# The first feed-forward of a decoder kernel: side work shared out anew among its four units, and each unit's down product issued in two halves

## The chip, the cores and the metric

The program runs on the 8 cores of one Trainium2 chip. Each core works alone on one half of the query positions of one of four batches; no core waits for another. A time is the device time in microseconds (us) of the slowest core. TensorE is called PE here, VectorE DVE, ScalarE ACT, GpSimd POOL and SyncE (which issues all DMAs) SP.

## The reference, cut to what matters

Two decoder layers. The change touches the stage of layer 0's feed-forward, and two pieces of side work that are done during it for later stages:

```python
def _L0_ffn_ref(x, w_gate, w_up, w_down):      # x: [4, 512, 512], inner width 2048
    h = silu(x @ w_gate) * (x @ w_up)
    h = _sparsify_2to4(h)                      # of each 4 neighbours the 2 largest |h| stay
    return h @ w_down

def _weight_quant(w):                          # layer 1's feed-forward, w1 w2 w3 of 1408 x 512
    scale = 1.0 / clip(mean(abs(w)), 1e-5)
    return clip(round(w * scale), -1.0, 1.0) / scale
# layer 1's scan needs softplus(dt) and u * softplus(dt), [512 channels, 512 positions]
```

## The kernel before

`stage_ffn0` holds the transposed, normalised tokens `ffn_xt` (512 positions) in SBUF. The inner width of 2048 is cut into four **units** `c` (`C0` = 4) of four **pieces** `j` (`M0` = 4) of 128 rows; piece `n = 4c + j`. The four pieces of a unit hold the four neighbours among which the 2-of-4 choice is made, so the choice needs a whole unit. Every product is written as three fp32r matmuls (`mm3`: high times high, high times low, low times high), so each weight has a high part made by ACT (`gu_hi`, `d_hi`) and a low part made by POOL (`lo_part`, line 112: the full value minus the high part).

Each engine runs its own program in order, and semaphores tie them together. There is no planner: the order is what the loops write.

- **PE**: for each piece 24 matmuls, 12 into a gate bank `ffn_g` and 12 into an up bank `ffn_u`. There are two banks of each, so piece n waits until `silu` and the multiply of piece n-2 are done. After the four pieces of unit c come the 48 matmuls of `down(c-1)` into four banks `ffn_o`, one for each tile of 128 tokens; after unit 3 come `down(2)` and `down(3)`. `down(c)` waits for `h_lo(c)` and for the low parts of its weights, and signals `down` at its end.
- **ACT**: per piece `gu_hi(n+2)`, `d_hi(n)`, then `silu` of the gate bank (into `ffn_sg`), then the scaling of 0 to 2 chunks of the ternary weights (lines 1042 and 1048). `h_abs` stands at the head of a unit and `h_hi` in front of the `silu` of its third piece. From unit 2 on `d_hi` waits for `down(c-2)`, whose weight buffer it fills; `h_hi(c)` waits for `down(c-1)`, since `ffn_hh` is one buffer.
- **DVE**: per piece the multiply `h` = silu times up (line 1207, one operand in PSUM). Ahead of the multiplies of unit c's first two pieces it does the choice for unit c-1: `compare` and `rank_a` (lines 1123, 1132) before the first, `rank_b` and `select` (lines 1139, 1146) before the second; `h_lo` comes after the third. The side work is `softplus(ct, part)` (lines 1162 to 1174, six operations on 128x512 for each of four channel tiles, one tile in each unit) and the clipping `ternary(q)` of the weight chunks (line 1189).
- **POOL**: per piece `gu_lo(n+2)` and the low part of the down weights (called `wd_lo(n)` below), and after a unit's last piece the four operations of `scan_inputs(c)` (lines 981 to 988).
- **SP**: the loads of weights and ternary chunks and the stores of the finished chunks, in one queue.

`BESIDE` says how many ternary chunks go with each piece: two with each of the four pieces of unit 0, then fewer.

Of the kernel before, what the change touches and what calls it, by code (L numbers as in the profile page):

```python
# [863 lines left out]
def stage_ffn0(nc, g):  # L864
    with ExitStack() as ctx:
# [3 lines left out]
                         "t_load0 t_load1 t_load2 t_load3 ones t_tot t_mean t_mrec t_scaled t_step t_quant t_store0 t_store1 t_store2 t_store3")  # L869
# [8 lines left out]
        series = sb("ffn0_series", [P, NT])  # L878
# [42 lines left out]
        with nc.Block() as block:
# [50 lines left out]
            def _(pool):  # L972
# [4 lines left out]
                def scan_inputs(ct):  # L977

                    dt, u = g.dt[:, ct], g.u[:, ct]
# [12 lines left out]
                for n in range(NPIECE):  # L992
# [5 lines left out]
                    if j == M - 1:  # L998
                        scan_inputs(c)
# [10 lines left out]
            def _(act):  # L1010
# [27 lines left out]
                def scaled(q):  # L1038
# [9 lines left out]
                    act.activation(tq[:, q % NT_BUF], traw[:, q % NT_BUF], ACT.Identity, bias=magic[:, 1:2]).then_inc(s["t_step"], 1)  # L1048
# [61 lines left out]
            def _(dve):  # L1110
# [1269 lines left out]
```

## Time and profile before

| | us |
|---|---|
| runs before, median of 2 | 716.6 (714.22 and 718.99) |
| the profiled execution, its own time | 710.72 |
| its span on the slowest core (core 5) | 708.9 |
| spans of the other cores | 702.8 to 707.9 |
| this stage on core 5, first gate matmul to last down matmul | 158.12 to 316.12 |
| matmuls in the stage | 16 pieces x 24 and 4 down products x 48 |

The 1.8 us between time and span lie around the program. Over the whole span PE is busy 84%, DVE 72%, ACT 57% and POOL 55%; the stage of the change is a good fifth of the span, and nothing of what follows it begins before its end, so a microsecond won or lost here is one of the whole.

### The profile page before, as it was taken

The page shows a single profiled execution, that of the slowest core. Times are in us where ns is not written, and L with a number is a line of the kernel's source. Part 1 is how long each engine was busy: PE and PEld are TensorE (multiplying, and loading weights), DVE is VectorE, ACT ScalarE, POOL GpSimd, SP SyncE. Part 2 cuts the span into 40 slices and gives each one's busy share as a digit, 9 for nine tenths or more (in the row PEclk, how much of TensorE's full clock was granted, in tenths as well). Part 3 has the DMA queues.
Part 4 walks back from the last instruction along what each step waited for, and adds up shares of the span by engine and source line. Part 5 has one row for each costly group of instructions (what it writes and reads, how often), then busy time and mean ns, then how long its engine had stood idle before and what let it go on. Part 6 is the DMA issues. An engine that isn't in the chain of part 4 may idle for free. (4 is left out here: it accounts for less than half of the span.)

```text
span 708.9 us, 8117 instructions; the slowest of 8 cores (702.8 to 708.9 us)
## 1 busy us (share of the span) xinstructions
PE 592.7 (84%) x2573; PEld 434.0 (61%) x2573; DVE 508.4 (72%) x782; ACT 406.4 (57%) x713; POOL 388.5 (55%) x358
## 2 busy tenths in 40 slices
PE   1876897769939999988795979999999999999365
PEld 0655663328737777766474857767676868776132
DVE  2587658543599989875484877878788878784665
ACT  3465643568937474633375565767666675666212
POOL 2135563003876566412076777697979697765700
PEclk9997999778969999999897999999999999999769
DMA  8722352317854563501644535342434434330070
GB/s 236 236 65 62 98 174 81 102 54 218 244 170 136 196 196 107 137 21 49 123 97 55 101 68 101 68 100 46 108 52 77 91 52 68 54 52 1 0 245 30
DMA packets 33434, 73.88 MB, mean 104 GB/s; under 512 B 5696, under 2 KB 11072, under 8 KB 32752
## 3 DMA queue, kind: packets, MB, share of 16 engines
q1 hardware_dynamic: 33392, 73.37, 41.1%
q8 instruction: 21, 0.34, 0.2%
q14 instruction: 21, 0.17, 0.1%
HBM read 62.41 MB, written 4.92 MB: 95 GB/s over the span
## 5 line engine op out<-in xcount | busy, mean ns | idle before, releaser
L1738 DVE TENSOR_TENSOR_SCAN scan_state<-scan_da,scan_state 128x512 f32<-128x512 f32 x64 | 102.6, 1605 | 7.7 <-ACT scan_da L1609 4.5
L1539 POOL TENSOR_TENSOR scan_state<-scan_u,scan_rows_b 128x512 f32<-128x512 f32 x64 | 100.5, 1570 | 0.0
L1566 POOL TENSOR_TENSOR scan_state<-scan_state,scan_rows_c 128x256 f32<-128x256 f32 x64 | 54.1, 845 | 68.9 <-DVE scan_state L1738 68.9
L1898 PE MATMUL pair_o<-hidden,pair_v 128*128 128x256 f32 x256 | 64.2, 396 | 6.7 <-DVE X L1733 6.7
L1720 DVE TENSOR_REDUCE pair_nmax<-pair_s 128x1 f32<-128x512 f32 x64 | 43.8, 684 | 36.2 <-PE pair_s L1874 36.1
L112 POOL TENSOR_TENSOR ffn_wgu<-down_raw,ffn_wgu 128x1024 fp32r<-128x1024 f32 x14 | 37.8, 2697 | 56.9 <-ACT ffn_wgu L1015 56.9
L1898 PEld LDWEIGHTS pair_o<-hidden,pair_v 128*128 128x128 f32 x256 | 50.1, 198 | 17.1 <-issue 9.3
L1651 ACT COPY hidden<-pair_t 128x512 f32<-128x512 f32 x64 | 37.5, 585 | 34.5 <-PE pair_t L1929 34.3
L1568 POOL TENSOR_TENSOR scan_y<-scan_y,scan_state 128x256 f32<-128x256 f32 x64 | 51.0, 796 | 5.0
L1882 PE MATMUL pair_o<-soft_ln,pair_ot 128*128 128x512 f32 x112 | 52.6, 592 | 0.0
L1609 ACT ACTIVATE scan_da<-scan_dt,scan_a_all 128x512 f32<-128x512 f32 x64 | 46.6, 729 | 1.1 <-DVE scan_state L1738 1.1
L1613 ACT ACTIVATE hidden<-pair_s,pair_nmax 128x512 f32<-128x512 f32 x64 | 44.0, 688 | 3.8 <-DVE pair_nmax L1720 3.6
L1929 PEld LDWEIGHTS pair_t<-ident,hidden 128*128 128x128 f32 x256 | 32.0, 142 | 18.8 <-issue 15.5
L106 PE MATMUL pair_s<-pair_kn,pair_qn 128*128 128x512 f32 x64 | 30.9, 483 | 13.1 <-DVE pair_qn L1715 11.2
L106 PE MATMUL ffn_g<-ffn_xt,ffn_wgu 128*128 128x512 f32 x64 | 27.7, 432 | 15.1 <-DVE hidden L1207 13.7
L1929 PE MATMUL pair_t<-ident,hidden 128*128 128x128 f32 x256 | 38.5, 273 | 0.0
L1727 DVE TENSOR_SCALAR hidden<-hidden,pair_prec 128x512 f32<-128x512 f32 x32 | 30.2, 943 | 1.1
L1123 DVE TENSOR_TENSOR ffn_ge<-ffn_abs 128x512 bf16<-128x512 f32 (+4 forms) x15 | 28.0, 1922 | 3.8 <-ACT ffn_abs L1029 3.8
L112 POOL TENSOR_TENSOR ffn_wd<-ffn_draw,ffn_wd 128x512 fp32r<-128x512 f32 x16 | 26.0, 1626 | 8.2 <-ACT ffn_wd L1022 8.2
L1882 PEld LDWEIGHTS pair_o<-soft_ln,pair_ot 128*128 128x128 f32 x112 | 21.1, 189 | 15.4 <-issue 13.4
L106 PE MATMUL ffn_o<-ffn_wd,ffn_hh 128*128 128x512 f32 x64 | 25.7, 402 | 2.6 <-DVE ffn_hh L112 2.5
L707 PE MATMUL att_tp<-ident,att_xn 128*128 128x128 f32 x64 | 11.2, 312 | 19.7 <-ACT att_xn L306 17.3
(342 smaller groups left out, 1753.1 us busy)
## 6 DMA issues: line engine op xcount, KB each, us to landing
ternary_abs<-in_ffn_w SPq DMA_DIRECT2D x24, 352.0 KB, 3.6
ternary_raw<-in_ffn_w SPq DMA_DIRECT2D x24, 352.0 KB, 4.5
down_raw<-in_ffn_w SPq DMA_DIRECT2D x16, 512.0 KB, 5.7
wq_dram<-ternary_quant SPq DMA_DIRECT2D x24, 176.0 KB, 4.0
wq<-wq_dram SPq DMA_DIRECT2D x3, 1408.0 KB, 13.0
ffn_draw<-in_ffn_w SPq DMA_DIRECT2D x16, 256.0 KB, 3.7
scan_rows_b<-bc_dram SPq DMA_DIRECT2D x16, 256.0 KB, 5.5
pair_qr<-pair_qr_hi SPq DMA_DIRECT2D x32, 128.0 KB, 2.3
```

The costliest lines, as they stand in the source:

```text
L106: pe.matmul(out, a[0], b[0], start=start, stop=False)
L112: return engine.tensor_tensor(out, full, hi.bitcast(F32), ALU.subtract)
L1539: pool.tensor_tensor(st[:, m % 3], g.u[:, ct], rows_b[:, n % NROW], ALU.mult).then_inc(s["dbu"], 1)
L1566: pool.tensor_tensor(own, own, rows_c[:, n % NROW], ALU.mult).then_inc(s["z"], 1)
L1568: pool.tensor_tensor(g.y[:, ct], g.y[:, ct], own, ALU.add).then_inc(s["y"], 1)
L1609: act.activation(da[:, n % 2], g.dt[:, n % CT], ACT.Exp, scale=a_all[:, n % CT, n // CT:n // CT + 1]).then_inc(s["da"], 1)
L1613: act.activation(pr_[:, q], sc[q % 2][:], ACT.Exp, bias=nmax[:, q:q + 1], accum_out=psum_[:, q:q + 1]).then_inc(s["exp"], 1)
L1720: dve.tensor_reduce(nmax[:, q:q + 1], sc[q % 2][:], AX_X, ALU.max, negate=True).then_inc(s["nmax"], 1)
L1738: dve.tensor_tensor_scan(st[:, n % 3], da[:, n % 2], st[:, n % 3], 0.0, ALU.mult, ALU.add).then_inc(s["scan"], 1)
L1882: last = pe.matmul(out[:], ot[:, slot(r, u), cols], g.wo1[:, r % 2, u * D:(u + 1) * D], start=u == 0, stop=u == U - 1)
L1898: done = pe.matmul(ob[0][:, cols], v[:, k, u * DV:(u + 1) * DV], pt[:, k, cols], start=k == 0, stop=k == NP - 1)
L1929: turned = pe.transpose(tb[q % 2][:, k * P:(k + 1) * P], pr_[:, q, k * P:(k + 1) * P], g.ident[:])
```

## The change

Five edits, all in `stage_ffn0`. On DVE the choice for unit 0 now follows the multiplies of unit 1's first two pieces; for later units it stays ahead of them. `softplus` goes by the table `SOFT`: two channel tiles in unit 0, one each in units 1 and 2, none in unit 3, with two buffers for the series (the second is the idle `latent_kr_in`). `scan_inputs` goes by the table `INPUTS`, after pieces 2, 6, 10 and 14 rather than 3, 7, 11 and 15. The eight ternary chunks of unit 0 lose their second ACT operation, and DVE does two operations on each in place of one. On PE `down(c)` is cut by token tiles: the lower half stands where the whole stood, the upper half behind the following unit's first piece.

```diff
+        OWN = sum(BESIDE[:M])
+        SOFT = {0: ((0, 0), (0, 1)), 1: ((0, 2),), 2: ((1, 0), (1, 1)), 3: ((1, 2),),
+                5: ((2, 0),), 6: ((2, 1),), 7: ((2, 2),), 9: ((3, 0),), 10: ((3, 1),), 11: ((3, 2),)}
+        INPUTS = {2: 0, 6: 1, 10: 2, 14: 3}
...
-                    if j == M - 1:
-                        scan_inputs(c)
+                    if n in INPUTS:
+                        scan_inputs(INPUTS[n])
...
+                    if q < OWN:
+                        return
                     act.wait_ge(s["t_scaled"], q + 1)
...
+                    if q < OWN:
+                        dve.wait_ge(s["t_scaled"], q + 1)
+                        if q >= NT_BUF:
+                            dve.wait_ge(t_store[q % NT_BUF], 16 * (q // NT_BUF))
+                        dve.tensor_scalar(out, traw[:, q % NT_BUF], MAGIC, -1.0, ALU.subtract, ALU.max).then_inc(s["t_step"], 1)
+                        dve.wait_ge(s["t_step"], q + 1)
+                        dve.tensor_scalar(out, out, 1.0, None, ALU.min).then_inc(s["t_quant"], 1)
+                        return
...
-                        if c:
+                        if c >= 2:
                             for step in beside[j]:
                                 step(c - 1)
...
                         dve.tensor_tensor(h[:, c % 2, j], sg[:, j % 2], up[j % 2][:], ALU.mult).then_inc(s["h"], 1)
+                        if c == 1:
+                            for step in beside[j]:
+                                step(0)
                         if c and j == 2:
                             h_lo(c - 1)
-                        softplus(c, j)
+                        for ct, part in SOFT.get(M * c + j, ()):
+                            softplus(ct, part)
...
+                        if c >= 2 and j == 0:
+                            down(c - 2, HIGH)
                     if c == 1:
                         pe.wait_ge(s["t_mean"], 1)
                     if c:
-                        down(c - 1)
+                        down(c - 1, LOW)
+                down(C0 - 2, HIGH)
                 down(C0 - 1)
```

On DVE, from the multiply of piece 0 to that of piece 1: before (`L1207` is the multiply, `ffn_series` the softplus, `ternary_quant` the clipping),

```order
L1207 TENSOR_TENSOR hidden<-ffn_sg,ffn_u 128x512
L1162 TENSOR_SCALAR ffn_series<-soft_t 128x512
L1164 TENSOR_TENSOR ffn_series<-ffn_series,soft_t 128x512
L1189 TENSOR_SCALAR ternary_quant<-ternary_quant 128x704 x2
L1207 TENSOR_TENSOR hidden<-ffn_sg,ffn_u 128x512
```

and the same stretch now:

```order
L1225 TENSOR_TENSOR hidden<-ffn_sg,ffn_u 128x512
L1171 TENSOR_SCALAR ffn_series<-soft_t 128x512
L1173 TENSOR_TENSOR ffn_series<-ffn_series,soft_t 128x512
L1177 SCALAR_TENSOR_TENSOR ffn_series<-ffn_series,soft_t 128x512 x2
L1201 TENSOR_SCALAR ternary_quant<-ternary_raw 128x704
L1203 TENSOR_SCALAR ternary_quant<-ternary_quant 128x704
L1201 TENSOR_SCALAR ternary_quant<-ternary_raw 128x704
L1203 TENSOR_SCALAR ternary_quant<-ternary_quant 128x704
L1225 TENSOR_TENSOR hidden<-ffn_sg,ffn_u 128x512
```

Four side operations between the two multiplies have become eight.

On DVE at the head of unit 1, from the multiply of piece 3: before,

```order
L1207 TENSOR_TENSOR hidden<-ffn_sg,ffn_u 128x512
L1189 TENSOR_SCALAR ternary_quant<-ternary_quant 128x704 x2
L1123 TENSOR_TENSOR ffn_ge<-ffn_abs 128x1536
L1123 TENSOR_TENSOR ffn_ge<-ffn_abs 128x1024
L1123 TENSOR_TENSOR ffn_ge<-ffn_abs 128x512
L1132 TENSOR_TENSOR ffn_rank<-ffn_ge 128x512 x4
L1207 TENSOR_TENSOR hidden<-ffn_sg,ffn_u 128x512
```

and now, where the first row is again the multiply of piece 3:

```order
L1225 TENSOR_TENSOR hidden<-ffn_sg,ffn_u 128x512
L1181 TENSOR_TENSOR latent_kr_in<-latent_kr_in,soft_ln 128x512
L1183 SCALAR_TENSOR_TENSOR latent_kr_in<-soft_t,latent_kr_in 128x512
L1201 TENSOR_SCALAR ternary_quant<-ternary_raw 128x704
L1203 TENSOR_SCALAR ternary_quant<-ternary_quant 128x704
L1201 TENSOR_SCALAR ternary_quant<-ternary_raw 128x704
L1203 TENSOR_SCALAR ternary_quant<-ternary_quant 128x704
L1225 TENSOR_TENSOR hidden<-ffn_sg,ffn_u 128x512
L1132 TENSOR_TENSOR ffn_ge<-ffn_abs 128x1536
L1132 TENSOR_TENSOR ffn_ge<-ffn_abs 128x1024
L1132 TENSOR_TENSOR ffn_ge<-ffn_abs 128x512
L1141 TENSOR_TENSOR ffn_rank<-ffn_ge 128x512 x4
```

The multiply of piece 4 has moved from behind the seven choice operations to ahead of them.

On PE in the middle of what was `down(0)`; here the buffer numbers are kept (`ffn0_o2` and `ffn0_o3` are the banks of the upper token tiles, `ffn0_g0` and `ffn0_u0` those of piece 8). Before,

```order
L106 MATMUL ffn0_o3<-ffn0_wd,ffn0_hh 128x512
L107 MATMUL ffn0_o3<-ffn0_wd,ffn0_hh 128x512
L108 MATMUL ffn0_o3<-ffn0_wd,ffn0_hh 128x512
L106 MATMUL ffn0_g0<-ffn0_xt,ffn0_wgu 128x512
L107 MATMUL ffn0_g0<-ffn0_xt,ffn0_wgu 128x512
L108 MATMUL ffn0_g0<-ffn0_xt,ffn0_wgu 128x512
```

and at the same six positions now:

```order
L106 MATMUL ffn0_u0<-ffn0_xt,ffn0_wgu 128x512
L107 MATMUL ffn0_u0<-ffn0_xt,ffn0_wgu 128x512
L108 MATMUL ffn0_u0<-ffn0_xt,ffn0_wgu 128x512
L106 MATMUL ffn0_o2<-ffn0_wd,ffn0_hh 128x512
L107 MATMUL ffn0_o2<-ffn0_wd,ffn0_hh 128x512
L108 MATMUL ffn0_o2<-ffn0_wd,ffn0_hh 128x512
```

Piece 8 now ends where the upper half of `down(0)` begins; the count of matmuls is the same.

## Rows read from the trace of the kernel before

**Rows 1.** Busy time of each engine in stretches of the stage; (x) counts instructions.

```profile
core 5: us, PE busy (x) PEld busy (x) DVE busy (x) ACT busy (x) POOL busy (x), PEclk, DMA share, GB/s
158.00:192.00 34.00, 33.88 (x134) 27.35 (x135) 14.68 (x23) 30.94 (x34) 18.34 (x11) 0.91 0.76 232
192.00:227.00 35.00, 23.39 (x89) 18.29 (x88) 33.75 (x30) 18.95 (x23) 24.29 (x13) 0.80 0.51 156
```

**Rows 2.** Who PE waited for from 158 to 332: total, times, longest.

```profile
PE ffn_g L106 <- DVE hidden L1207: 13.7, 4, 11.3
PE ffn_o L106 <- DVE ffn_hh L112: 2.5, 1, 2.5
```

**Rows 3.** PE in order of time: start, duration, line, tile; in brackets idle before.

```profile
205.88 0.76 PE L106 MATMUL ffn_g<-ffn_xt,ffn_wgu 128*128 128x512 f32 x1 [11.32 <-DVE hidden L1207]
206.44 0.63 PE L107 MATMUL ffn_g<-ffn_xt,ffn_wgu 128*128 128x512 f32 x1
...
211.56 0.55 PE L107 MATMUL ffn_u<-ffn_xt,ffn_wgu 128*128 128x512 f32 x1
...
220.38 0.40 PE L106 MATMUL ffn_o<-ffn_wd,ffn_hh 128*128 128x512 f32 x1
...
231.31 0.40 PE L106 MATMUL ffn_g<-ffn_xt,ffn_wgu 128*128 128x512 f32 x1
...
289.56 0.39 PE L106 MATMUL ffn_o<-ffn_wd,ffn_hh 128*128 128x512 f32 x1
```

**Rows 4.** DVE in order of time: two softplus operations of piece 1.

```profile
175.55 3.08 DVE L1168 SCALAR_TENSOR_TENSOR ffn_series<-ffn_series,soft_t 128x512 f32<-128x512 f32 x2
```

**Rows 5.** POOL in order of time, over the same microseconds.

```profile
173.98 2.40 POOL L112 TENSOR_TENSOR ffn_wgu<-down_raw,ffn_wgu 128x1024 fp32r<-128x1024 f32 x1 [3.21 <-ACT ffn_wgu L1015]
176.34 1.75 POOL L112 TENSOR_TENSOR ffn_wd<-ffn_draw,ffn_wd 128x512 fp32r<-128x512 f32 x1
```

**Rows 6.** DVE's side operations where POOL is idle; the last by source line.

```profile
238.34 0.42 DVE L1162 TENSOR_SCALAR ffn_series<-soft_t 128x512 f32<-128x512 f32 x1
251.46 0.34 DVE L1189 TENSOR_SCALAR ternary_quant<-ternary_quant 128x704 bf16<-128x704 bf16 x1
283.68 1.41 DVE L1168 SCALAR_TENSOR_TENSOR ffn_series<-ffn_series,soft_t 128x512 f32<-128x512 f32 x2
L2130 DVE TENSOR_SCALAR ffn_hq<-ffn_h x2: 895/895/895, 693.0 to 699.2; 128x1408 bf16<-128x1408 f32 x2
```

**Rows 7.** DVE in unit 1, from the first comparison to `h_lo(0)`.

```profile
192.79 6.71 DVE L1123 TENSOR_TENSOR ffn_ge<-ffn_abs 128x1536 bf16<-128x1536 f32 x3 [1.46 <-ACT ffn_abs L1029]
199.54 5.59 DVE L1132 TENSOR_TENSOR ffn_rank<-ffn_ge 128x512 bf16<-128x512 bf16 x4
...
217.05 2.28 DVE L112 TENSOR_TENSOR ffn_hh<-hidden,ffn_hh 128x2048 fp32r<-128x2048 f32 x1
```

**Rows 8.** POOL's operations in unit 0: low parts, then `scan_inputs(0)`.

```profile
167.12 2.39 POOL L112 TENSOR_TENSOR ffn_wgu<-down_raw,ffn_wgu 128x1024 fp32r<-128x1024 f32 x1 [22.36 <-ACT ffn_wgu L1015]
169.47 1.30 POOL L112 TENSOR_TENSOR ffn_wd<-ffn_draw,ffn_wd 128x512 fp32r<-128x512 f32 x1
...
189.15 1.39 POOL L981 TENSOR_TENSOR scan_dt<-scan_dt,soft_ln 128x512 f32<-128x512 f32 x1
190.52 1.06 POOL L982 TENSOR_SCALAR scan_u<-scan_u,started 128x256 f32<-128x256 f32 x1
```

**Rows 9.** ACT: `silu(4)` and `d_hi(8)`.

```profile
194.12 0.58 ACT L1086 ACTIVATE ffn_sg<-ffn_g 128x512 f32<-128x512 f32 x1
...
231.56 0.62 ACT L1022 CAST ffn_wd<-ffn_draw 128x512 fp32r<-128x512 f32 x1 [2.88 <-PE ffn_o L108]
```

**Rows 10.** DVE: multiply of piece 0, `h_lo(1)`, `h_lo(2)`.

```profile
169.43 0.69 DVE L1207 TENSOR_TENSOR hidden<-ffn_sg,ffn_u 128x512 f32<-128x512 f32 x1 [9.75 <-ACT ffn_sg L1086]
...
252.31 2.29 DVE L112 TENSOR_TENSOR ffn_hh<-hidden,ffn_hh 128x2048 fp32r<-128x2048 f32 x1
...
286.23 2.29 DVE L112 TENSOR_TENSOR ffn_hh<-hidden,ffn_hh 128x2048 fp32r<-128x2048 f32 x1
```

More of the change, by code:

```diff
@@ L868, in stage_ffn0 @@
                          "z_load norm xt xt_in d_ps d_in ln_stats ln_var eps rstd ln_out kr gb a_exp consts r_load "
-                         "t_load0 t_load1 t_load2 t_load3 ones t_tot t_mean t_mrec t_scaled t_step t_quant t_store0 t_store1 t_store2 t_store3")
+                         "t_load0 t_load1 t_load2 t_load3 ones t_tot t_mean t_mrec t_scaled t_less t_step t_quant t_store0 t_store1 t_store2 t_store3")
         M = M0
@@ L877, in stage_ffn0 @@
         xt = g.xt
-        series = sb("ffn0_series", [P, NT])
+        series_of = (sb("ffn0_series", [P, NT])[:], g.kr_in[:].rearrange("p t a d -> p (t a d)"))
         sg = sb("ffn0_sg", [P, 2, NT])
@@ L1046, in scaled @@
                         act.wait_ge(t_store[q % NT_BUF], 16 * (q // NT_BUF))
-                    act.activation(tq[:, q % NT_BUF], traw[:, q % NT_BUF], ACT.Identity, bias=magic[:, 1:2]).then_inc(s["t_step"], 1)
+                    act.activation(tq[:, q % NT_BUF], traw[:, q % NT_BUF], ACT.Identity, bias=magic[:, 1:2]).then_inc(s["t_less"], 1)
                 def normalise(t):
@@ L1154, in softplus @@
                 def softplus(ct, part):
-                    t, steps = g.soft_t[:, ct], 6 * ct
+                    t, steps, series = g.soft_t[:, ct], 6 * ct, series_of[ct % 2]
                     if part == 0:
@@ L1167, in softplus @@
                             dve.wait_ge(s["soft"], steps + n)
-                            dve.scalar_tensor_tensor(out=series[:], in0=series[:], scalar=term, in1=t, op0=ALU.add, op1=ALU.mult).then_inc(s["soft"], 1)
+                            dve.scalar_tensor_tensor(out=series, in0=series, scalar=term, in1=t, op0=ALU.add, op1=ALU.mult).then_inc(s["soft"], 1)
                     elif part == 2:
@@ L1171, in softplus @@
                         dve.wait_ge(s["ln"], 1)
-                        dve.tensor_tensor(series[:], series[:], g.soft_ln[:, ct], ALU.subtract).then_inc(s["soft"], 1)
+                        dve.tensor_tensor(series, series, g.soft_ln[:, ct], ALU.subtract).then_inc(s["soft"], 1)
                         dve.wait_ge(s["soft"], steps + 5)
-                        dve.scalar_tensor_tensor(out=series[:], in0=t, scalar=SMALL, in1=series[:], op0=ALU.is_lt, op1=ALU.mult).then_inc(s["soft"], 1)
+                        dve.scalar_tensor_tensor(out=series, in0=t, scalar=SMALL, in1=series, op0=ALU.is_lt, op1=ALU.mult).then_inc(s["soft"], 1)
                 def means():
@@ L1246, in key @@
                     dve.tensor_copy(out[:, 1], out[:, 0]).then_inc(s["kr"], 1)
+                dve.wait_ge(s["dt"], CT)
                 for t in range(NP):
@@ L1267, in _, with down @@
             def _(pe):
-                def down(c):
-                    pe.wait_ge(s["h_lo"], c + 1)
-                    pe.wait_ge(s["wd_lo"], M * c + M)
-                    for t in range(NP):
+                def down(c, tiles=range(NP)):
+                    if tiles[0] == 0:
+                        pe.wait_ge(s["h_lo"], c + 1)
+                        pe.wait_ge(s["wd_lo"], M * c + M)
+                    for t in tiles:
                         if c == C0 - 1 and t == NP // 2:
@@ L1278, in down @@
                             last.then_inc(s["o_ps"], 1)
-                    if c < C0 - 1:
+                    if c < C0 - 1 and tiles[-1] == NP - 1:
                         last.then_inc(s["down"], 1)
+                LOW, HIGH = range(NP // 2), range(NP // 2, NP)
                 pe.wait_ge(s["ones"], 1)
```

14 lines of the change are left out of this document (7 added, 7 removed).

## The prediction

> **What bounds the kernel now.** I read the busy time by stretch first, then who PE waited for, then PE, DVE and POOL side by side. In unit 0 PE is busy throughout, ACT nearly so (30.94 of 34 us), DVE 14.68 and POOL 18.34 [rows 1]. In the next 35 us this turns: DVE is busy 33.75 us and PE 23.39. PE's waits in the stage are one of 11.3 us, three small ones that come to 2.4 us, and one of 2.5 us at the tail [rows 2]. The long one stands before piece 6, which needs the multiply of piece 4; that multiply stood behind `compare` and `rank_a`, which took 6.71 and 5.59 us [rows 3, 7]. After it matmuls start 0.43 us apart where a later down product has 0.228 (48 matmuls from 220.38 to 231.31) [rows 3]; the 12 steps from 206.44 to 211.56 and the two before them are at the lower of the two clock levels (1.2 GHz), and cost 14 x 0.2 = 2.8 us. So at most 13.7 + 2.8 + 2.5 = 19 us are there to win, 2.7%. At the warm pace a piece is 24 x 0.23 = 5.5 us and half a down product the same.
>
> **DVE and POOL take turns.** The two softplus operations at 175.55 take 3.08 us together; where POOL is idle the same pair takes 1.41 [rows 4, 6]. POOL's 2.40 us operation ends at 176.38; if the first waits for that and then runs 0.7, it ends at 177.1; POOL's next one was issued at 176.34, takes 1.75 rather than 1.30, and ends at 178.09; the second then runs 0.6 and ends at 178.6, which is what the row says [rows 4, 5, 8]. So one waits for the whole of the other's operation, in turns. Seven choice operations took 12.3 us in this way while POOL was never idle. The multiply `h` is different: with an operand in PSUM it takes 0.69 us with POOL at work beside it from 169.47 on [rows 8, 10]. What matters for the change is therefore not DVE's idle time alone but the sum of both engines' work.
>
> **Unit 0, on the path: compare(0) starts 8.5 us later.** From the multiply of piece 0 (169.43) on, DVE has now: four multiplies of 0.6 = 2.4; two softplus tiles, each 0.42 + 5 x 0.70 = 3.9, so 7.8; for eight ternary chunks one clip of 0.34 and one first step. The trace has no such step; nearest is a scalar operation from f32 to bf16 over twice the width, 895 ns, so half of it, 0.45 to 0.5 [rows 6]. That is 8 x 0.82 = 6.5. In turns with POOL: 14.3 us. POOL has, up to the low part of piece 3: four `wd_lo` of 1.30, three `gu_lo` of 2.4, and `scan_inputs(0)`, which was last and now stands behind piece 2: 1.39 + 1.06 and two more of the first one's size, 1.3 each without waits, 5.0 [rows 8]. Sum 17.4. If nothing overlaps, 169.4 + 14.3 + 17.4 = 201.1 (the multiplies run beside POOL), and after the multiply of piece 4 compare(0) begins at 201.7, against 192.79 before [rows 7]. The other bound is perfect overlap: DVE's own 16.7 us end before piece 3 does, and then the multiply of piece 4 decides, after `silu(4)` (194.12 + 0.58): compare(0) at 195.5, +2.7. I take +8.5, close to the full sum, since in the choice operations the two engines did serialise almost fully. ACT loses 8 x 0.88 us of work here; it gains nothing, as ACT waits for DVE's multiplies and chunks. PE falls behind in this unit too, but it has room until down(0).
>
> The Trainium skill (SBUF — State Buffer, "Who interferes with whom") puts it as a lock: a vector operation in a two-port mode, or with two SBUF inputs, and a GpSimd operation exclude each other for the whole instruction. The trace agrees (3.08 us for a pair worth 1.41). By that rule the eight new first steps escape the lock if they aren't in such a mode, and compare(0) would slip by up to 8 x 0.45 = 3.6 us less; 895 ns for 1408 elements is 0.64 ns each, where the multiply needs 0.69 us for 512, so I count them as locked.
>
> **From compare(0) to down(0): +7.0 us in all.** Before, this chain ran from 192.79 to the end of `h_lo(0)`, 219.33: 26.5 us [rows 7]. Now the multiply of piece 4 is ahead of it (-0.6), softplus(1, 0) and (1, 1) are gone (0.42 + 3 x 0.70 = -2.5), softplus(2, 0) is in (+1.1), and POOL has `scan_inputs(1)` in it (+5.0) but no longer `gu_lo(6)` and the last step of `scan_inputs(0)` (-2.4, -1.3). Net -0.7. So `h_lo(0)` ends at 219.33 + 8.5 - 0.7 = 227.1 and down(0) begins at 227.4, against 220.38 [rows 3]. The 11.3 us stall before piece 6 is gone, but pieces 6 and 7 aren't what releases the next unit; the stall reappears before down(0).
>
> **Unit 2: +4.3 us.** PE has by then been idle for some 10 us, as it was before piece 6 in the old order, and down(0) starts at the low clock: +2.8, now on the path. The split brings no time: `silu(8)` stands behind `d_hi(8)` on ACT, and `d_hi(8)` waits for the whole of down(0), as the 2.88 us before 231.56 show [rows 9]. The upper half ends when the whole plus piece 8 did before, so `silu(8)` comes no earlier; its 0.6 us predecessor, once done beside piece 8, is now in front of it: +0.6. Softplus no longer lies behind the multiply of piece 8: -1.1. `scan_inputs(2)`, once beside the next compare, now falls before `h_lo(1)`: between 0 and its 5.0 us, I take half, +2.5. Slack before: `h_lo(1)` ended at 254.60 and down(1) began at 255.4, less 0.3 for the handover: -0.5. Sum +4.3.
>
> **Unit 3: +1.2 us.** The same terms without the clock: +0.6 - 1.1 + 2.5, less a slack of 0.8 (`h_lo(2)` ended at 288.52, down(2) began at 289.56 [rows 3, 10]).
>
> **The tail: 0.** `scan_inputs(3)` no longer slows the last comparisons, but `h_hi(3)` waits for down(2) in any case, since `ffn_hh` is one buffer; freed comparisons only wait longer there, and the 2.5 us of [rows 2] stay.
>
> Total 7.0 + 4.3 + 1.2 = +12.5 us. The profiled execution of 710.72 would take 723.2; it lies 5.9 below the median of the runs shown. On the median, 716.6 + 12.5 = **729.1 us**, +1.7%. A measurement tells about 2% from no change, 14.3 us; the forecast lies just inside.
>
> **The rivals.**
> 1. *The lag compounds* (slower still). Late multiplies in unit 0 delay ACT, so `gu_hi(6)` and POOL's low parts come late and units 2 and 3 take all 5.0 us of `scan_inputs`: +8.5 on the start of down(0), 6.8 and 3.7 in the units, and a second clock loss of 1.6: +20.6, 737. For it: each of DVE's many short operations can meet a POOL operation of 2.4 us. Against it: the total work per unit from unit 2 on falls slightly.
> 2. *Unit 0 has room* (about the same). If POOL's gaps (its idle 15.7 of 34 us [rows 1]) take in DVE's new work, compare(0) begins at 195.5 and down(0) at 219.33 + 2.7 - 0.7 + 0.3 = 221.6, +1.2. With 2.8 for the clock and half the unit terms, about +5, 722.
> 3. *The stall before piece 6 goes and doesn't come back* (faster). It needs the chain from compare(0) to `h_lo(0)` to shrink from 26.5 us to 16, so that pieces 6 and 7 run unbroken and down(0) starts at 206: 11.3 + 2.8 = 14.1 less, and with the three small waits (2.4) -16.5, 700. For it: the chain less POOL's 13.7 us of low parts and scan work is only 12 us, so it decides whether POOL's work falls into the chain's own waits for ACT. Against it: in the old order it did not. At half effect it gives -8, 709.
>
> By the rule of the lock rivals 2 and 3 need luck in the phases, since one engine's work always adds to the other's.
>
> **How the numbers follow.** Forecast (+9 to +17, or 726 to 734) 0.50; rival 1 (+17 to +24) 0.20; rival 2 (-2 to +9) 0.20; rival 3 (below -2) 0.10, half of it beyond -2%. The range leaves out rival 3 and the upper third of rival 1: 715 to 738. Slower by over 2% (+14.3) are rival 1 and half of the forecast's case: 0.45. Faster by over 2%: 0.05. Within 2%: 0.50.
>
> **What the profile after would show.** compare(0) starting near 201; DVE busy nearly all of 170 to 227; PE waiting not 11 us before piece 6 but about 10 before the first `ffn_o` of down(0), at the low clock after it; ACT's `d_hi(8)` waiting for PE through piece 8 and the upper half; `silu(8)` right behind. If instead down(0) starts before 222, the unit 0 term is wrong; if `h_lo(1)` keeps its 2.3 us and down(1) follows piece 11 at once, the unit 2 term is. The prediction falls altogether if DVE and POOL operations overlap more freely than in the rows read.

## The result, and the profile after

| | before | after |
|---|---|---|
| median, us | 716.43 (10 runs) | 729.59 (11 runs, 725.94 to 736.22) |
| profiled execution, its own time | 710.72 | 730.7 |
| spans of the cores | 702.8 to 708.9 | 710.8 to 728.9 |

The ratio of after to before is **1.0228**, with an interval of 1.0173 to 1.0282: 2.3% slower, where it stays open whether by more or by less than 2%. Ratios compare executions in the faster of the two states of such a program alone, and of the profiled executions only e2's is a slow one. The medians differ by 13.2 us; the ratio would make it 16.3. The forecast was +12.5 us and 729.1.

The page of after shows core 0, which enters the stage late (its first `ffn_wgu` low part on DVE starts at 163.66; on the eight cores 154.5 to 163.7, before 155.0 to 159.6). That spread comes from ahead of the stage, and it is why I compare stretches and not clock times. The first window of [rows 1], and one of 38 us where [rows 1] has 35, for core 0:

```profile
core 0: us, PE busy (x) PEld busy (x) DVE busy (x) ACT busy (x) POOL busy (x), PEclk, DMA share, GB/s
158.00:192.00 34.00, 22.71 (x77) 17.25 (x76) 17.56 (x21) 21.54 (x24) 14.32 (x8) 0.69 0.43 131
192.00:230.00 38.00, 32.99 (x120) 26.56 (x119) 36.58 (x40) 14.81 (x18) 26.00 (x14) 0.78 0.62 201
```

In the second window DVE is busy 36.58 of 38 us, as it was 33.75 of 35 before. Who PE waited for from 158 to 345, which answers to [rows 2]:

```profile
PE ffn_g L106 <- DVE hidden L1225: 13.2, 5, 5.9
PE ffn_o L106 <- issue: 8.8, 1, 8.8
PE ffn_o L106 <- DVE ffn_hh L112: 2.5, 1, 2.5
```

The 11.3 us wait before piece 6 is gone. In its place stand five waits of 13.2 us in all before pieces, and one of 8.8 us before the first `ffn_o` of down(0) (5.2 to 8.8 us on the eight cores). The view names no releaser for it (`issue`), but that matmul starts 0.1 us after the end of `h_lo(0)` at 235.33. PE in order of time there (start, duration; answers to [rows 3]):

```profile
235.43 0.77 PE L106 MATMUL ffn_o<-ffn_wd,ffn_hh 128*128 128x512 f32 x1 [8.78 <-issue]
236.00 0.63 PE L107 MATMUL ffn_o<-ffn_wd,ffn_hh 128*128 128x512 f32 x1
...
238.98 0.63 PE L108 MATMUL ffn_o<-ffn_wd,ffn_hh 128*128 128x512 f32 x1
239.41 0.47 PE L106 MATMUL ffn_o<-ffn_wd,ffn_hh 128*128 128x512 f32 x1
...
249.68 0.43 PE L106 MATMUL ffn_o<-ffn_wd,ffn_hh 128*128 128x512 f32 x1
```

Nine steps are 0.43 us apart, the lower clock level (1.2 GHz) after the idle 8.8 us, as foreseen; on the eight cores they are 6 to 12, where the forecast had 14. 249.68 is the upper half, behind piece 8.

DVE of the same core, from the multiply of piece 0 to `h_lo(0)` (answers to [rows 4, 7, 10]):

```profile
178.28 0.69 DVE L1225 TENSOR_TENSOR hidden<-ffn_sg,ffn_u 128x512 f32<-128x512 f32 x1 [11.78 <-ACT ffn_sg L1095]
...
187.97 1.58 DVE L1201 TENSOR_SCALAR ternary_quant<-ternary_raw 128x704 bf16<-128x704 f32 x1
...
192.71 0.52 DVE L1201 TENSOR_SCALAR ternary_quant<-ternary_raw 128x704 bf16<-128x704 f32 x1
...
198.19 4.52 DVE L1177 SCALAR_TENSOR_TENSOR latent_kr_in<-latent_kr_in,soft_t 128x512 f32<-128x512 f32 x2
...
208.87 0.69 DVE L1225 TENSOR_TENSOR hidden<-ffn_sg,ffn_u 128x512 f32<-128x512 f32 x1 [0.97 <-ACT ffn_sg L1095]
209.47 7.45 DVE L1132 TENSOR_TENSOR ffn_ge<-ffn_abs 128x1536 bf16<-128x1536 f32 x3
216.95 2.40 DVE L1141 TENSOR_TENSOR ffn_rank<-ffn_ge 128x512 bf16<-128x512 bf16 x4
...
233.05 2.28 DVE L112 TENSOR_TENSOR ffn_hh<-hidden,ffn_hh 128x2048 fp32r<-128x2048 f32 x1
```

and POOL beside it (answers to [rows 5, 8]):

```profile
187.81 1.36 POOL L112 TENSOR_TENSOR ffn_wd<-ffn_draw,ffn_wd 128x512 fp32r<-128x512 f32 x1
...
198.09 2.38 POOL L112 TENSOR_TENSOR ffn_wgu<-down_raw,ffn_wgu 128x1024 fp32r<-128x1024 f32 x1 [2.35 <-ACT ffn_wgu L1022]
200.41 1.75 POOL L112 TENSOR_TENSOR ffn_wd<-ffn_draw,ffn_wd 128x512 fp32r<-128x512 f32 x1
```

The softplus pair at 198.19 is the turn-taking of [rows 4, 5] once more: the first of the two waits out POOL's 2.38 us (200.47), POOL's next waits for it, and the second waits for that one (202.16) and ends at 202.7; 4.52 us for work of 1.41. The new first ternary step takes 0.52 us alone and 1.58 where POOL had begun its operation 0.16 us earlier (187.81).

ACT waits for late loads in the same stretch, which is another possible cause:

```profile
191.62 0.97 ACT L1049 ACTIVATE ternary_raw<-ternary_raw,ternary_magic,ternary_mrec 128x704 f32<-128x704 f32 x1 [5.31 <-DMA ternary_raw<-in_ffn_w]
```

They don't set the pace here: DVE is idle for some 1.5 us in all of the 31.2 us between the multiply of piece 0 and compare(0), so what makes compare(0) late is what DVE does or sits out in turns.

ACT at piece 8, where [rows 9] had `d_hi(8)` alone:

```profile
255.76 0.62 ACT L1029 CAST ffn_wd<-ffn_draw 128x512 fp32r<-128x512 f32 x1 [12.21 <-PE ffn_o L108]
256.29 0.59 ACT L1095 ACTIVATE ffn_sg<-ffn_g 128x512 f32<-128x512 f32 x1
```

`d_hi(8)` waits through piece 8 and the upper half (12.21 us on PE), and `silu(8)` stands right behind it.

**The stage by stretches.** The start of the first `ffn_wgu` low part, of the multiplies 0, 8 and 12 and of `compare(0)`, and the ends of `h_lo`, read from DVE's rows on each core; the table gives the median over the eight cores, in us (so the stretches need not add up to the stage exactly). "Tail" is from the end of `h_lo(2)` to the end of the last `ffn_hh` operation.

| | mult. 0 to compare(0) | to h_lo(0) | to mult. 8 | to h_lo(1) | to mult. 12 | to h_lo(2) | tail | stage |
|---|---|---|---|---|---|---|---|---|
| before | 22.1 | 27.2 | 18.4 | 16.9 | 18.3 | 15.6 | 22.0 | 153.6 |
| after | 31.2 | 25.8 | 21.1 | 19.4 | 19.4 | 17.0 | 21.7 | 168.3 |
| e1 down(c) whole | 31.3 | 25.7 | 20.8 | 17.6 | 18.0 | 15.4 | 21.8 | 163.0 |
| e2 scan late | 30.2 | 24.9 | 21.0 | 17.8 | 20.6 | 15.6 | 22.0 | 165.2 |
| e3 scan and softplus as before | 26.3 | 25.3 | 19.7 | 17.8 | 21.5 | 15.6 | 22.0 | 161.0 |
| e4 d_hi behind silu | 30.7 | 25.6 | 14.4 | 22.9 | 16.9 | 17.8 | 21.7 | 163.8 |
| e5 ternary step on ACT | 28.6 | 24.2 | 19.7 | 19.4 | 18.9 | 17.0 | 21.7 | 162.0 |
| e6 choice order alone | 25.2 | 25.2 | 17.5 | 16.8 | 18.3 | 15.6 | 22.2 | 153.4 |
| e7 scan left out | 29.0 | 22.4 | 19.7 | 17.8 | 20.5 | 15.7 | 22.0 | 160.1 |
| e8 PSUM operands and tables | 23.2 | 23.0 | 18.6 | 16.9 | 18.3 | 15.6 | 22.0 | 151.2 |
| e9 PSUM operands alone | 23.8 | 23.2 | 18.4 | 16.8 | 18.2 | 15.6 | 22.0 | 151.3 |
| e10 tables alone | 22.7 | 25.4 | 19.5 | 16.8 | 18.0 | 15.6 | 22.0 | 153.5 |
| e11 as e9 | 23.9 | 23.3 | 18.4 | 16.8 | 18.3 | 15.6 | 22.0 | 151.9 |
| e12 as e8 | 23.0 | 22.4 | 19.9 | 16.8 | 18.2 | 15.7 | 22.0 | 150.7 |

The stage has grown by 14.7 us; on single cores it is 152.8 to 154.0 before and 165.8 to 171.8 after, so no core's stage is near the other's. It isn't the granted clock of core 0 either: core 6, whose granted clock over its span is 0.938, has the same 31.3 us from multiply 0 to compare(0).

The column "to mult. 8" does depend on the granted clock. After, core 0 and core 6 over 13 us each of it:

```profile
core 0: us, PE busy (x) PEld busy (x) DVE busy (x) ACT busy (x) POOL busy (x), PEclk, DMA share, GB/s
242.00:255.00 13.00, 13.00 (x52) 10.77 (x52) 7.62 (x9) 1.55 (x2) 3.02 (x1) 0.85 0.57 172
core 6: us, PE busy (x) PEld busy (x) DVE busy (x) ACT busy (x) POOL busy (x), PEclk, DMA share, GB/s
228.00:241.00 13.00, 13.00 (x58) 10.61 (x57) 7.95 (x10) 1.88 (x2) 3.04 (x1) 1.00 0.54 170
```

Cores 1, 4 and 5 of after are like core 0 (0.81), and these four have 21.6 us in this column; the others have the full 1.00 and 20.5 us, as all cores of before have the full one. So about a microsecond in this column can be the clock's and not the edit's.

**The same by the starts of the down products**, which are the bounds that the prediction adds up by (PE's rows, median over the cores, us):

| | mult. 0 to down(0) | to down(1) | to down(2) | to the end |
|---|---|---|---|---|
| before | 50.3 | 35.1 | 34.0 | 21.0 |
| after | 56.9 | 41.9 | 35.7 | 20.9 |
| difference, and forecast | +6.6, +7.0 | +6.8, +4.3 | +1.7, +1.2 | 0, 0 |
| e1 | 57.1 | 38.3 | 34.0 | 21.0 |
| e2 | 54.9 | 42.3 | 34.6 | 21.0 |
| e6 | 50.3 | 35.2 | 34.0 | 21.1 |
| e7 | 51.4 | 40.0 | 34.6 | 21.0 |
| e8, e12 | 48.3, 47.3 | 35.1, 35.1 | 34.0, 34.0 | 21.0, 21.0 |
| e9, e11 | 48.0, 48.4 | 35.1, 35.1 | 34.0, 34.0 | 21.0, 21.0 |
| e10 | 49.0 | 35.8 | 34.0 | 21.0 |

### The profile page after: what moved, and what is told of

The parts are those of the page before. It is cut to its first block and busy times, and to the rows that moved or that the text cites. A ratio compares the mean times of both kernels' runs of the same rounds, so it can differ in the third digit from the quotient of the medians.

```text
span 728.9 us, 8116 instructions; the slowest of 8 cores (710.8 to 728.9 us)
## 1 busy us (share of the span) xinstructions
PE 609.6 (84%) x2571; PEld 445.3 (61%) x2573; DVE 522.4 (72%) x790; ACT 400.1 (55%) x705; POOL 386.8 (53%) x358
## 5 line engine op out<-in xcount | busy, mean ns | idle before, releaser
L1767 DVE TENSOR_TENSOR_SCAN scan_state<-scan_da,scan_state 128x512 f32<-128x512 f32 x64 | 104.5, 1635 | 7.7 <-ACT scan_da L1638 4.6
L106 PE MATMUL ffn_g<-ffn_xt,ffn_wgu 128*128 128x512 f32 x64 | 29.6, 462 | 14.5 <-DVE hidden L1225 13.2
L106 PE MATMUL pair_s<-pair_kn,pair_qn 128*128 128x512 f32 x64 | 31.2, 488 | 9.7 <-DVE pair_qn L1744 7.8
L1225 DVE TENSOR_TENSOR hidden<-ffn_sg,ffn_u 128x512 f32<-128x512 f32 x16 | 10.9, 680 | 29.0 <-ACT ffn_sg L1095 29.0
L1756 DVE TENSOR_SCALAR hidden<-hidden,pair_prec 128x512 f32<-128x512 f32 x32 | 30.2, 945 | 1.1
L1911 PEld LDWEIGHTS pair_o<-soft_ln,pair_ot 128*128 128x128 f32 x112 | 21.1, 189 | 15.4 <-issue 13.4
L707 PE MATMUL att_tp<-ident,att_xn 128*128 128x128 f32 x64 | 11.2, 312 | 21.3 <-ACT att_xn L306 18.9
## 6 DMA issues: line engine op xcount, KB each, us to landing
wq<-wq_dram SPq DMA_DIRECT2D x3, 1408.0 KB, 11.3
```

The lines of the kernel that those rows point to most:

```text
L106: pe.matmul(out, a[0], b[0], start=start, stop=False)
L1767: dve.tensor_tensor_scan(st[:, n % 3], da[:, n % 2], st[:, n % 3], 0.0, ALU.mult, ALU.add).then_inc(s["scan"], 1)
L1911: last = pe.matmul(out[:], ot[:, slot(r, u), cols], g.wo1[:, r % 2, u * D:(u + 1) * D], start=u == 0, stop=u == U - 1)
```

## The experiments

Theory: the added DVE work in turns with POOL delays compare(0), the chain behind it keeps its length, and the units' multiplies come later. Rivals: POOL's `scan_inputs` does most of it; the split is free; the choice order is what counts. e1 to e5 and e7 start from the kernel after, the others from the kernel before. Each ratio is to the kernel before, timed beside it. The intervals of e1 to e4 all overlap that of the change itself (1.0173 to 1.0282), so for these the stretches of the traces decide, not the times.

**e1, down(c) whole again.**

```diff
-                        if c >= 2 and j == 0:
-                            down(c - 2, HIGH)
...
-                        down(c - 1, LOW)
-                down(C0 - 2, HIGH)
+                        down(c - 1)
```

> The changed kernel with down(c) whole again behind piece 4c+7; all else as changed. Measure: the stage on each core, from DVE's first low part of the gate weights to the end of its last h_lo, median of the eight cores: 153.6 us before, 168.4 changed (spans differ by several us for what lies ahead of the stage, the stage does not). Theory 1 (DVE and POOL take turns, and the side work was put where both are full): the split costs only d_hi in front of silu, 0.6 us in each of two units, and what the phases make of it; 1 to 4 us come back, stage 164.5 to 167.5, compare(0) unmoved. Theory 2 (the split is the loss, because silu(8) and silu(12) wait for the upper half): 10 us or more come back, stage 158 or less.

Measured: 1.0119 (1.0012 to 1.0225), stage 163.0, so 5.3 us come back, between the ranges of the two theories, where my step for the split had 0.6 in each of two units. Nothing changes up to `h_lo(0)`, little to multiply 8 (0.3; 0.6 between the cores of full granted clock), and then 1.8, 1.4 and 1.6 us. By the down products it is 3.6 us in unit 2 and 1.7 in unit 3. ACT on core 3:

```profile
240.80 0.62 ACT L1029 CAST ffn_wd<-ffn_draw 128x512 fp32r<-128x512 f32 x1 [5.42 <-PE ffn_o L108]
246.34 0.60 ACT L1095 ACTIVATE ffn_sg<-ffn_g 128x512 f32<-128x512 f32 x1 [4.91 <-PE ffn_u L108]
```

With the whole product ahead of piece 8, `d_hi(8)` is done 4.9 us before `silu(8)` is due. With the halves, `d_hi(8)` comes only just ahead of multiply 8, and the POOL operation that it releases and ACT's next weight parts fall behind it, into the stretch to `h_lo(1)`. The start of the next product is late as well. When that product could start and when it did, after, core 6 (DVE's `h_lo(1)`):

```profile
258.81 2.80 DVE L112 TENSOR_TENSOR ffn_hh<-hidden,ffn_hh 128x2048 fp32r<-128x2048 f32 x1
```

and PE over the same time:

```profile
255.37 0.76 PE L106 MATMUL ffn_g<-ffn_xt,ffn_wgu 128*128 128x512 f32 x1 [3.24 <-DVE hidden L1225]
255.94 0.63 PE L107 MATMUL ffn_g<-ffn_xt,ffn_wgu 128*128 128x512 f32 x1
...
260.20 0.63 PE L108 MATMUL ffn_g<-ffn_xt,ffn_wgu 128*128 128x512 f32 x1
...
263.63 0.40 PE L106 MATMUL ffn_o<-ffn_wd,ffn_hh 128*128 128x512 f32 x1
```

PE waits 3.24 us before piece 11, then runs its gate half at the lower clock, 0.43 us a step, so down(1) starts at 263.63, 2.0 us after `h_lo(1)` ended (261.6). Over the cores this delay is 0.1 to 2.1 us, median 1.5; in e1 the delay is 0.1 to 0.2 us, and the wait before piece 11 is 1.5 to 1.6 us on seven cores, with no step at the lower clock behind it, and absent on one. The delay goes with the clock and not with the wait alone: seven cores of after have this wait of 3.2 us, and behind it four have 13 such steps, two have 8 and one, core 7, has none; there down(1) starts 0.1 us after `h_lo(1)`.

**e2, scan_inputs after pieces 3, 7, 11 and 15 again; e3, softplus one tile a unit again as well.**

```diff
-        SOFT = {0: ((0, 0), (0, 1)), 1: ((0, 2),), 2: ((1, 0), (1, 1)), 3: ((1, 2),),
-                5: ((2, 0),), 6: ((2, 1),), 7: ((2, 2),), 9: ((3, 0),), 10: ((3, 1),), 11: ((3, 2),)}
-        INPUTS = {2: 0, 6: 1, 10: 2, 14: 3}
+        SOFT = {M * ct + part: ((ct, part),) for ct in range(CT) for part in range(3)}     # e3 alone
+        INPUTS = {3: 0, 7: 1, 11: 2, 15: 3}                                                # e2 and e3
```

> The changed kernel with POOL's scan_inputs back behind pieces 3, 7, 11 and 15; softplus, ternary chunks, choice order and split as changed. Theory 1: 5 us of POOL's work leave unit 0's pieces (they fall into the comparisons instead) and 5 us leave the stretch ahead of each h_lo; stage 159 to 162 (8 us back), compare(0) some 3 to 5 us earlier after the multiply of piece 0 than the 31.2 us now. Theory 3 (DVE's own added work is the loss and POOL is no part of it): stage within 1 us of 168.4, compare(0) unmoved.

> The changed kernel with both tables as before: one softplus tile in each unit, scan_inputs behind each unit's last piece. Left of the change: ternary chunks on DVE, choice order, split. Theory 1: unit 0 loses 3.9 us of DVE's locked work besides; stage 156 to 159 (about 11 us back). Theory 2 (the split): stage stays above 163. Theory 3: 3.9 us back at most, 164 or more.

Measured: e2 1.0111 (0.9958 to 1.0265), stage 165.2; e3 1.0139 (1.0041 to 1.0237), stage 161.0. Both stages are longer than theory 1 had them (159 to 162, and 156 to 159). In unit 0 the scan work was worth 1.0 us, not its 5.0; from e2 to e3 the extra softplus tile gives back 3.9 us there (30.2 to 26.3), the full 3.9 that I had put on it without turns. In unit 2 the scan term is 1.6 us from multiply 8 to `h_lo(1)`, in unit 3 1.4, though e2 loses 1.2 again before multiply 12: from down(0) to down(1) it is no shorter than the change (42.3 for 41.9 us).

**e4, d_hi behind silu in the first piece of units 2 and 3.**

```diff
-                        d_hi(n)
+                        if c < 2 or j:
+                            d_hi(n)
...
+                        if c >= 2 and j == 0:
+                            d_hi(n)
```

> The changed kernel with one move on ACT: in the first piece of units 2 and 3 d_hi comes behind silu in place of ahead of it, so silu(8) and silu(12) no longer wait for the upper half of the down product two units back. If the reading of the split in the prediction holds (the wait in d_hi takes away what the split could give), DVE's idle 7 us before the multiply of piece 8 and 1 to 4 us before that of piece 12 go, and 4 to 8 us come back, stage 160 to 164. If those waits are covered by work that is the bound anyway, the stage stays at 168.

Measured: 1.0122 (0.9992 to 1.0252), stage 163.8, 4.5 us back. ACT on core 3:

```profile
242.76 0.60 ACT L1096 ACTIVATE ffn_sg<-ffn_g 128x512 f32<-128x512 f32 x1 [5.90 <-PE ffn_u L108]
249.12 0.62 ACT L1029 CAST ffn_wd<-ffn_draw 128x512 fp32r<-128x512 f32 x1 [5.76 <-PE ffn_o L108]
```

`silu(8)` no longer waits for the upper half, and multiply 8 comes 6.7 us earlier after `h_lo(0)` (6.1 between cores of full granted clock); 3.5 of these are lost again before `h_lo(1)`, since piece 9's operations wait behind the same `d_hi(8)`. So with this order on ACT 4.5 of the 5.3 us that the split costs come back, and the split is still no better than the whole product (163.0).

**e5, the second ternary step on ACT again.** `OWN = 0` in place of `OWN = sum(BESIDE[:M])`.

> The changed kernel with the eight ternary chunks of unit 0 as before (two ACT operations, one DVE operation each); tables, choice order and split as changed. Stretches are medians of the eight cores: from the multiply of piece 0 to compare(0) 31.2 us now, 22.1 before. The prediction put 8 x 0.48 = 3.8 us of the slip down to these chunks. If DVE's locked work in unit 0 is what makes it late: that stretch 26.5 to 28, stage 163 to 165. If ACT's load in unit 0 matters instead (it was 91% busy there and gets 7 us back), the stretch grows or stays.

Measured: 1.0130 (1.0094 to 1.0166), stage 162.0, 6.3 us back, 2.6 of them up to compare(0) (28.6, just above the range), 1.6 up to `h_lo(0)` and 1.4 before multiply 8 (0.8 between cores of full granted clock). Eight operations of 0.52 us alone are 4.2 us.

**e6, the kernel before with the choice order alone.**

```diff
-                        if c:
+                        if c >= 2:
                             for step in beside[j]:
                                 step(c - 1)
...
+                        if c == 1:
+                            for step in beside[j]:
+                                step(0)
```

> The kernel before with one edit of the change alone: in unit 1 the multiplies of pieces 4 and 5 ahead of the choice for unit 0. PE's 11.3 us wait before piece 6 goes. Theory 1: the chain from compare(0) to h_lo(0) (27.2 us) is what releases down(0); it starts 2.5 us later, behind silu(4), and loses one multiply; PE waits before down(0) instead. Stage 152.5 to 155.5, the time of before within 0.5%. Rival 3 of the prediction (the wait before piece 6 goes and doesn't come back): stage 140 to 146, 1.5% faster or more.

Measured: 1.0001 (0.9965 to 1.0036), stage 153.4 (152.2 to 155.7 on six cores; 162.0 and 161.3 on cores 4 and 5, whose granted clock over the span is 0.907 and 0.900). PE's waits on core 2:

```profile
PE ffn_g L106 <- DVE hidden L1207: 10.3, 3, 8.2
PE ffn_o L106 <- DVE ffn_hh L112: 4.2, 2, 2.4
```

Its DVE, where multiply 4 now precedes the comparisons:

```profile
191.24 0.69 DVE L1207 TENSOR_TENSOR hidden<-ffn_sg,ffn_u 128x512 f32<-128x512 f32 x1 [3.07 <-ACT ffn_sg L1086]
191.84 8.76 DVE L1123 TENSOR_TENSOR ffn_ge<-ffn_abs 128x1536 bf16<-128x1536 f32 x3
```

Multiply 4 comes 10.4 us sooner after multiply 0 (24.6 us for 35.0), and the time doesn't move: compare(0) waits for multiply 4 and starts 3.1 us later, and the chain to `h_lo(0)` is 2.0 us shorter, so `h_lo(0)` ends about 1 us later, and down(0) now starts right behind it. Before, down(0) started 1.05 us after `h_lo(0)`, when PE was done with piece 7 [rows 3, 7]: PE's long wait was on the path then, but the choice's own chain was only 1 us shorter and takes its place. Down(0) starts 50.3 us after multiply 0 in both.

**e7, scan_inputs on one column.** Its four operations keep their waits.

```diff
-                    pool.tensor_tensor(dt, dt, g.soft_ln[:, ct], ALU.add).then_inc(s["sum"], 1)
+                    pool.tensor_tensor(dt[:, 0:1], dt[:, 0:1], g.soft_ln[:, ct, 0:1], ALU.add).then_inc(s["sum"], 1)
...
```

> The changed kernel with POOL's four scan_inputs operations cut to one column each, so that dt and u of the later scan are not updated beyond their first column: 5 us of POOL's work per unit are left out. Price of POOL's work that lies beside DVE's, in stretches: theory 1 says 1 us off the stretch up to compare(0) (moving it away gave 1.0), 2 to 3 us off compare(0) to h_lo(0) (25.8 now) and about 2.5 us off each of the stretches from the multiplies of pieces 8 and 12 to the next h_lo (19.4 and 17.0 now); stage 158 to 162. If the two engines overlap freely: 168 in all, nothing changed.

Measured: 1.0090 (1.0061 to 1.0120), stage 160.1: 8.2 us for 4 x 5.0 us of POOL work, of which 2.2 before compare(0) and 3.4 in the chain behind it. Even so the stage is 6.5 us longer than before, from DVE's own work, the choice order and the split together; this run doesn't part them.

**e8, a version from these readings.** If turns are the price, operations that take none should win. In unit 0's choice ACT writes the absolute values of pieces 1 to 3 into the down product's idle banks, beside those of pieces 0 to 2 in SBUF, and the comparisons take one input there. Against before, the tables move little: tile 0's softplus and `scan_inputs(0)` come one piece earlier, and tile 1's first two softplus operations stand behind the multiply of piece 5.

```diff
+        SOFT = {0: ((0, 0), (0, 1)), 1: ((0, 2),), 5: ((1, 0), (1, 1)), 6: ((1, 2),), 8: ((2, 0),), 9: ((2, 1),), 10: ((2, 2),),
+                12: ((3, 0),), 13: ((3, 1),), 14: ((3, 2),)}
+        INPUTS = {2: 0, 7: 1, 11: 2, 15: 3}
...
+                        act.activation(a[:, 0:M - 1], h[:, 0, 0:M - 1], ACT.Abs)
+                        for j in range(1, M):
+                            last = act.activation(op[j][:], h[:, 0, j], ACT.Abs)
...
+                            for k in range(n):
+                                last = dve.tensor_tensor(ge[:, at + k], a[:, i], op[i + 1 + k][:], ALU.is_ge)
```

> A candidate against the kernel before, built on it. (a) For unit 0 ACT writes the magnitudes of pieces 1 to 3 into the idle down banks in PSUM, and DVE does the six comparisons one by one, each with one operand in PSUM. The turn-taking was never seen with an operand in PSUM, so these should take about 0.7 us each beside POOL: 4.2 us in place of 7.2, against 1.3 us more on ACT ahead of them. (b) Channel tile 0's softplus in pieces 0 and 1 and scan_inputs(0) behind piece 2, tile 1 in pieces 5 and 6, the rest as before. If one PSUM operand keeps an operation out of the turns, the stretch from compare(0) to h_lo(0) falls from 27.2 to 22 to 24 us and the stage from 153.6 to 149 to 151, 0.4 to 0.6% faster. If not, six operations take more turns than three and the stage is 153.6 or more.

Measured: **0.9941** (0.9919 to 0.9963), stage 151.2, the chain 23.0 us, as expected if the operand counts.

**e9 to e12, which half of e8 does it.** e9 is the PSUM operands alone, e10 the tables alone, e11 and e12 are e9 and e8 once more on another chip.

> The kernel before, with one part of the last run alone: in unit 0 the absolute values of pieces 1 to 3 go to the down product's banks as well, and six of the comparisons read one of their two inputs there. If that operand is what shortened the choice of unit 0 (six comparisons of 0.61 us beside a GpSimd operation that runs, where the pair beside it waits), the stretch from the multiply of piece 4 being ready to compare's end shrinks by 2 to 3 us and the whole by 2 to 3 us: ratio 0.996 to 0.997, most of the last run's gain. Rival: the last run's gain came from the tables, and this is 1.000 with ACT's three extra operations as its cost.

> The kernel before, with only the last run's tables of softplus and scan_inputs: less of both in the chain from compare(0) to h_lo(0), one tile of softplus more ahead of it. If work taken out of the chain between compare(0) and h_lo(0) is worth its full time there (softplus parts 2.5 us, no GpSimd operation put in), the chain shrinks from 27.2 to about 24.5 us, compare(0) starts 1 to 2 us later for the added tile, and the whole gains 1 to 2 us: ratio 0.997 to 0.999. Rival: PSUM operands did it all and this is 1.000 to 1.003, since the added tile ahead costs what the chain gives back.

> The kernel before with the PSUM operands of unit 0's choice alone, a second time, beside the version with the tables too, since the first timing said 1.0011 while the trace showed the stage 2.3 us shorter in the median of the cores. If the trace is right the ratio is near 0.997 (2.3 of 709) and the same as that of the version with both parts, within 0.002. Rival: the tables carry it, and this is 1.000 or more while the version with both stays near 0.994.

> The version with both parts on another chip: 0.994 if the first result holds, 0.997 if the stage's 2.4 us in the trace are all there is to gain. Nearer to 1.000 would mean that the first result was the chip's and not the kernel's.

Measured: e9 1.0011 (0.9973 to 1.0049), e10 0.9935 (0.9870 to 1.0001), e11 0.9969 (0.9913 to 1.0025), e12 0.9957 (0.9908 to 1.0005). Up to down(0) each half is shorter than before by itself: the operands by 2.3 and 2.0 us (e9, e11), the tables by 1.3 (e10), both together by 2.0 and 3.0 (e8, e12); behind down(0) nothing differs but the clock. e10's stage of 153.5 hides that, since four of its cores (0, 1, 6 and 7) had a lower granted clock before multiply 8. Core 0, and core 5, which had the full one:

```profile
core 0: us, PE busy (x) PEld busy (x) DVE busy (x) ACT busy (x) POOL busy (x), PEclk, DMA share, GB/s
232.00:245.00 13.00, 13.00 (x51) 10.79 (x51) 10.04 (x8) 2.84 (x3) 7.28 (x4) 0.81 0.77 231
core 5: us, PE busy (x) PEld busy (x) DVE busy (x) ACT busy (x) POOL busy (x), PEclk, DMA share, GB/s
220.00:230.00 10.00, 10.00 (x45) 8.18 (x44) 9.72 (x8) 2.84 (x3) 8.23 (x4) 1.00 0.73 227
```

Cores 2 to 5 take 138.3 us from multiply 0 to the stage's end in the median, where before took 140.4. What e10 expected was right in sign and not in its reason: the tables take no softplus out of the chain (tile 1's first two parts stay ahead of `h_lo(0)`) and add no tile ahead of it. What gets shorter is more likely the turns, since `scan_inputs(0)` no longer lies beside compare(0) (on core 5 it ends at 184.05 and compare(0) starts at 187.27); no run shows that alone. The times agree less well: e9's interval leaves out the 0.9967 that 2.3 us would give, while e11, the same kernel, has 0.9969, and e10's holds the 0.998 of its stretches. So e8 is faster than both kernels, by its own interval; in the stretches each half has a share, and how the two add up stays open. The row itself is plain. DVE in e9, core 3:

```profile
195.22 3.68 DVE L1130 TENSOR_TENSOR ffn_ge<-ffn_abs,ffn_o 128x512 bf16<-128x512 f32 x6 [2.44 <-ACT ffn_o L1032]
```

and POOL beside it:

```profile
196.24 2.35 POOL L112 TENSOR_TENSOR ffn_wgu<-down_raw,ffn_wgu 128x1024 fp32r<-128x1024 f32 x1 [0.55 <-ACT ffn_wgu L1015]
```

Six comparisons take 0.61 us each, and POOL's operation 2.35, near its usual 2.39 [rows 8], while before the same comparisons took 6.71 and in e6 8.76 us.

## Why the prediction came out right in the sum, and where its steps missed

The main reading holds for the first part: compare(0) starts late, and down(0) with it, 6.6 us of some 15. Of the rest the split has 5.3, which I held nearly free. That 729.1 lies within 0.5 us of the median of 729.59 is luck: the ratio makes it +16.3 and the stage grew by 14.7 for a forecast of +12.5, and the sum came near because steps that missed cancel.

- **Unit 0, compare(0) +8.5: measured +9.1** (22.1 to 31.2). The size was right, but part of it was right by cancelling. Softplus has its 3.9 (e3), the ternary step 2.6 (e5). `scan_inputs(0)`, 5.0 in my sum, is worth 1.0 moved (e2) and 2.2 left out (e7). The choice order, which I charged 0.6 for the multiply of piece 4, costs 3.1 when made alone (e6), since compare(0) then waits for the multiply of piece 4.
- **compare(0) to `h_lo(0)` -0.7: measured -1.4.** The stall came back before down(0), as predicted: 8.8 us where I said about 10. With down(0) now right behind `h_lo(0)`, both steps come to +6.6 up to down(0), for +7.0. That pieces 6 and 7 don't release the next unit is so after, but it was not so before, when down(0) waited for piece 7 (e6).
- **Turns.** By the Trainium skill (SBUF — State Buffer, "Who interferes with whom") the new first steps would have escaped if they were outside a two-port mode, up to 3.6 us less. They took 1.58 us with POOL at work and 0.52 without, so counting them as locked was right. The same section says that an operation with at most one SBUF input, outside those modes, does not contend; e9's comparisons agree, with 0.61 us each.
- **Unit 2, +4.3: measured +6.8, the term that was mis-sized** (down(0) to down(1), 35.1 to 41.9 us). Up to multiply 8 it is +3.6 for the forecast's clock and `d_hi`, 2.8 + 0.6; the steps at the lower level were 6 to 12 and not 14, and on four cores another microsecond comes from the granted clock of 0.81 to 0.85, which no step of mine had. From multiply 8 to down(1) it is +3.1 (17.8 to 20.9) for -1.1 + 2.5 - 0.5 = +0.9.
- **The split's cost, 0.6 in each unit: the step that failed.** With down(c) whole (e1) all of these 3.1 us are gone (17.8 again), though `scan_inputs(2)` still stands where the change put it; without the split unit 3 has its old 34.0 us as well. So the split costs 3.6 and 1.7 us, 5.3 in all. I priced `d_hi(8)` as one operation ahead of `silu(8)`; it also holds up what ACT and POOL owe to pieces 9 to 11. With it goes the slack of 0.5: I let down(1) follow `h_lo(1)` at once, but piece 11 had become late, and down(1) starts 1.5 us behind it in the median, before 0.9.
- **`scan_inputs(2)` and (3), 2.5 each.** Moved back (e2), unit 2 is not shorter (42.3 us), and left out (e7) it is by 1.9; unit 3 is by 1.1 in both.
- **Unit 3, +1.2: measured +1.7.** The size was right and the terms were not: without the split there is no growth (e1), with scan work and softplus as changed. As e1 to e5 overlap (5.3 + 3.1 + 4.2 for e3 over e2 + 6.3 = 18.9 us for a stage that grew by 14.7), part of what I put on the scan work is the same time as the split's.
- **Tail, 0: measured -0.3.**
- **Rivals.** Rival 1 (the lag compounds, 737) is not what happened, though its second clock loss was there before down(1), on six of eight cores. Rival 2 (unit 0 has room) is refuted by 31.2. Rival 3 (the stall goes and doesn't return) is refuted by e6, in which it goes and nothing is gained.

The stage is 2.2 us longer than forecast, nearly all of it in unit 2.

## What to carry to other kernels

A long wait on TensorE is worth only as much as the next chain behind it is shorter: e6 took 3 us off the longest wait and 10 us off the multiply's lateness for no time at all. Before work is moved onto VectorE beside a busy GpSimd, add both engines' times in that stretch, and do not count on VectorE's idle time; the sum is an upper bound. Where a product is cut in two, look at what its completion signal releases on the other engines, and put nothing urgent behind that wait. Before two traces are compared stretch by stretch, compare their granted clocks in that stretch.

## What of the hardware was unexpected

- One PSUM operand takes a two-input comparison out of the turns altogether: 3.68 us for six beside a running POOL operation, against the 6.71 to 8.76 us that three wider ones over as many elements took with both inputs in SBUF.
- The turns do not cost their full work: of 20 us of scan work 8.2 us showed up in the stage (e7), and in unit 0 moving 5 us away gave 1.0 (e2).
- The same TensorE wait of 3.2 us in seven cores of one execution was followed by 13 steps at the lower clock level on four of them, by 8 on two and by none on one.
- Within one execution four cores had a granted clock of 0.81 to 0.85 over a stretch of matmuls in which the other four had 1.00, which made it a microsecond longer.
